# Folding the gate, up, q and k biases into the weights on the chip, with a single last tile

## The edit

A normalised row sums to zero over its 256 columns. So if x + 1 is multiplied instead of x, a weight matrix whose column means were replaced by bias / 256 yields x W + b. The kernel now adds the bias / 256 to each raw gate/up weight (and q/k weight) and takes off the column mean: TensorE computes minus the mean with a matrix of -1/256 and adds the bias by a selecting matrix, VectorE adds the result to the raw weights before ScalarE and GpSimd split them. The copies of the transposed rows add 1. The 176 bias matmuls ahead of gate, up, q and k go; those of down and of the output projection stay, with the selecting matrix in place of the ones. The biases no longer go through DRAM: they are loaded three times into rows of one buffer, and the three bf16 parts are made there, ahead of the first normalisation. Since the sorted pairs fill at most 71 tiles, the last step works on one tile instead of two.

```diff
+FULL = T * TOPK // P + E - 1
+def halves(s):
+    return min(2, FULL - 2 * s) if isinstance(s, int) else 2
...
-                    for at, n, col in ((0, 32, B_UP), (32, 16, B_DN), (48, 2, B_QK), (50, 2, B_QK + H), (52, 2, B_O)):
-                        sp.dma_start(bias_dram[:, col:col + P * n].rearrange("k (p c) -> p k c", p=P),
-                                     bparts[:, :, at:at + n]).then_inc(bias_stored, 16)
...
-            sp.dma_start(biases[0:3, :], bias_dram[:, :]).then_inc(bias_ready, 16)
...
-                    for u in range(2):
+                    for u in range(halves(s)):
                         pool.indirect_dma_start(xg[:, k, u, :], None, xn_dram[n],
...
+            act.wait_ge(bias_zeroed, 1)
+            for q in (0, Q32, Q64):
+                act.dma_start(bstage[q:q + E, 0:F], bup).then_inc(bias_loaded, 16)
+                act.dma_start(bstage[q:q + E, F:NB], bdn).then_inc(bias_loaded, 16)
+                for src, at in ((bq, 0), (bk, H), (bo, F)):
+                    act.dma_start(bstage[q + E:q + E + 1, at:at + H],
+                                  src.rearrange("(a o) -> a o", a=1)).then_inc(bias_loaded, 16)
-            def high_up(e, b, k):
-                act.wait_ge(raw_loaded[b], 32 * (k + 1))
+            def high_up(e, b):
+                act.wait_ge(folded, e + 1)
...
+                    nc.scalar.activation(xT[0][:, b, 0:n],
+                                         ps[:, b, :].rearrange("p (u c t) -> p u c t", u=2, c=KC)[:, 0:n], ACT.Copy, bias=1.0).then_inc(l.x_hi, 1)
...
+            def column_means(e, b, k):
+                pe.wait_ge(raw_loaded[b], 32 * (k + 1))
+                o = ps[:, 2 + b, :]
+                for c in range(KC):
+                    nc.tensor.matmul(o, mean_w[:, :], raw[:, b, c * F:(c + 1) * F], start=(c == 0), stop=False)
+                nc.tensor.matmul(o, select[:, bass.ds(e, 1), :].rearrange("p a m -> p (a m)"), biases[:, 0:F],
+                                 start=False, stop=True).then_inc(fold_ps, 1)
+            def first_norm(g, j, it):
+                b, static = j % 2, isinstance(g, int)
+                if static and g == 1:
+                    pe.wait_ge(bias_split, 1)
+                if b:
+                    column_means(it * 2 + j // 2, j // 2, it)
+                if not (static and g == NG - 1):
+                    xn_transpose(L[0], g + 1, 1 - b)
+                logits(L[0], g, b)
...
-                    bias(o, e * F + B_UP, F)
                     for c in range(KC):
...
-                    up(s, b, 1, e[1])
+                    if halves(s) == 2:
+                        up(s, b, 1, e[1])
...
-                    bias(o, B_QK, 2 * H)
...
             def split_biases():
+                dve.wait_ge(bias_loaded, 16 * 15)
+                up = bstage[:, 0:F].rearrange("p (f c) -> p f c", c=2)
+                st.done(v.tensor_scalar(up[:, :, 1], up[:, :, 1], shift, None, ALU.add))
+                st.done(v.tensor_single_scalar(bstage[:, 0:F], bstage[:, 0:F], 1.0 / H, ALU.mult))
+                st.done(v.tensor_copy(biases[:, :], bstage))
+                st.done(v.tensor_tensor(bres, bstage, biases[:, :], ALU.subtract))
+                for q in (Q32, Q64):
+                    st.done(v.tensor_copy(biases[q:q + 32, :], bres[q:q + 32]))
+                st.done(v.tensor_tensor(bres[Q64:Q64 + 32], bres[Q64:Q64 + 32], biases[Q64:Q64 + 32, :], ALU.subtract))
+                v.tensor_copy(biases[Q64:Q64 + 32, :], bres[Q64:Q64 + 32]).then_inc(bias_split, 1)
+            def fold(e, b):
+                dve.wait_ge(fold_ps, e + 1)
+                w = raw[:, b, 0:KC * F].rearrange("p (c f) -> p c f", c=KC)
+                v.tensor_tensor(w, w, ps[:, 2 + b, None, :].to_broadcast([P, KC, F]), ALU.add).then_inc(folded, 1)
...
             def ln_step(g, j, it):
+                if static and g == 0:
+                    split_biases()
...
+                if b:
+                    fold(it * 2 + j // 2, j // 2)
...
+                if n == 0:
+                    fold(E, 0)
```

More of the change, by code:

```diff
@@ L46 @@
 NCONST = C_E + E
[L49 to L52, removed]
+NB = F + H
+Q32, Q64 = 32, 64
 WORK = 8192
+def halves(s):
+    return min(2, FULL - 2 * s) if isinstance(s, int) else 2
 def wait(eng, sem, n):
@@ L148, in build @@
         q_dram = scratch("q_dram", [P, NT, H])
-        bias_dram = scratch("bias_dram", [3, NB], BF16)
         xs = sb("xs", [P, NT, H], F32)
@@ L157, in build @@
         biases = sb("biases", [P, NB], BF16)
+        select = sb("select", [P, E + 1, P], BF16)
+        mean_w = sb("mean_w", [P, P], F32)
         xT = [sb(f"xT_{h}", [P, 2, 2, KC, P], F32R) for h in ("hi", "lo")]
@@ L227, in build @@
         qin = area(3136, 4, 2, H)
[L228 to L231, removed]
+        iint = area(6208, 256, dt=I32)
+        bstage = area(6464, NB)
+        bres = area(7232, NB)
         x_loaded = [sem(f"x_loaded{c}") for c in range(4)]
@@ L240, in build @@
         raw_lo = sem("raw_lo")
+        fold_ps = sem("fold_ps")
+        folded = sem("folded")
         bias_loaded = sem("bias_loaded")
         bias_split = sem("bias_split")
-        bias_stored = sem("bias_stored")
-        bias_ready = sem("bias_ready")
         bias_zeroed = sem("bias_zeroed")
@@ L337, in store_xn @@
                     load_x(g + 1)
-                if static and g == 3:
-                    sp.wait_ge(bias_split, 1)
-                    for at, n, col in ((0, 32, B_UP), (32, 16, B_DN), (48, 2, B_QK), (50, 2, B_QK + H), (52, 2, B_O)):
-                        sp.dma_start(bias_dram[:, col:col + P * n].rearrange("k (p c) -> p k c", p=P),
-                                     bparts[:, :, at:at + n]).then_inc(bias_stored, 16)
                 if static and g == NG - 1:
@@ L353, in _ @@
             stages(sp, store_xn)
-            sp.wait_ge(bias_stored, 16 * 5)
-            sp.wait_ge(bias_zeroed, 1)
-            sp.dma_start(biases[0:3, :], bias_dram[:, :]).then_inc(bias_ready, 16)
             def wait_scattered(n):
                 for k in range(RING):
-                    sp.wait_ge(L[n].scattered[k], 32 * (NP // RING))
+                    sp.wait_ge(L[n].scattered[k], 16 * sum(halves(s) for s in range(k, NP, RING)))
             wait_scattered(0)
@@ L422, in make_iotas @@
                     st.done(nc.gpsimd.tensor_copy(dst[:, :, :], iint[:, 0:n * 2].rearrange("p (a b) -> p a b", b=2)))
+            nc.gpsimd.memset(bstage, 0.0).then_inc(bias_zeroed, 1)
             make_iotas()
-            nc.gpsimd.memset(biases[:, :], 0.0).then_inc(bias_zeroed, 1)
             pool.sem_inc(iotas_made, 1)
@@ L570, in first_norm @@
                 if j % 2:
-                    high_up(it * 2 + j // 2, j // 2, it)
+                    high_up(it * 2 + j // 2, j // 2)
             stages(act, first_norm)
@@ L574, in _ @@
             logits_out(L[0], NG - 1, 1)
-            act.wait_ge(raw_loaded[0], 32 * (E // 2 + 1))
+            act.wait_ge(folded, E + 1)
             nc.scalar.activation(qk_w[0][:, :, :], raw[:, 0, 0:KC * 2 * H].rearrange("p (c f) -> p c f", c=KC),
@@ L595, in x_hi @@
                     act.wait_ge(l.x_T, s + 1)
-                    nc.scalar.activation(xT[0][:, b], ps[:, b, :].rearrange("p (u c t) -> p u c t", u=2, c=KC),
-                                         ACT.Copy).then_inc(l.x_hi, 1)
+                    n = halves(s)
+                    nc.scalar.activation(xT[0][:, b, 0:n],
+                                         ps[:, b, :].rearrange("p (u c t) -> p u c t", u=2, c=KC)[:, 0:n], ACT.Copy, bias=1.0).then_inc(l.x_hi, 1)
                 def a_hi(s, b):
@@ L601, in a_hi @@
                     wait(act, l.y_ps, s - 1)
-                    nc.scalar.activation(aTb[b][0], ps[:, 6, :].rearrange("p (u c t) -> p u c t", u=2, c=KC),
-                                         ACT.Copy).then_inc(l.a_hi, 1)
+                    n = halves(s)
+                    nc.scalar.activation(aTb[b][0][:, 0:n],
+                                         ps[:, 6, :].rearrange("p (u c t) -> p u c t", u=2, c=KC)[:, 0:n], ACT.Copy).then_inc(l.a_hi, 1)
                 def half_glu(s, b, u):
@@ L615, in y_out @@
                     wait(act, l.scattered[k], 32 * rounds)
-                    nc.scalar.activation(ysb[:, k], ps[:, 7, :].rearrange("p (u h) -> p u h", u=2),
+                    n = halves(s)
+                    nc.scalar.activation(ysb[:, k, 0:n], ps[:, 7, :].rearrange("p (u h) -> p u h", u=2)[:, 0:n],
                                          ACT.Copy).then_inc(l.y_sb, 1)
@@ L624, in step @@
                     a_hi(s - 1, 1 - b)
-                    half_glu(s, b, 1)
+                    if halves(s) == 2:
+                        half_glu(s, b, 1)
                     if not (isinstance(s, int) and s < 2):
@@ L653, in xT_high @@
                 nc.scalar.activation(xT[0][:, b], ps[:, b, :].rearrange("p (u c t) -> p u c t", u=2, c=KC),
-                                     ACT.Copy).then_inc(A.x_hi, 1)
```

(80 more changed lines are left out.)

## What the kernel has to compute

```python
def _layernorm(x, axis=-1, eps=1e-05):
    m = jnp.mean(x, axis=axis, keepdims=True)
    v = jnp.var(x, axis=axis, keepdims=True)
    return (x - m) / jnp.sqrt(v + eps)
# experts, E = 8, K = 2, H = I = 256
    top_vals, top_idx = jax.lax.top_k(x @ router_weight, K)
    scores = jax.nn.softmax(top_vals, axis=-1)
    gu = jnp.einsum('th,ehf->tef', x, gate_up_proj) + gate_up_proj_bias
    gate, up = jnp.minimum(gu[..., ::2], LIMIT), jnp.clip(gu[..., 1::2], -LIMIT, LIMIT)
    act = (up + 1.0) * gate * jax.nn.sigmoid(gate * ALPHA)
    down = jnp.einsum('tei,eih->teh', act, down_proj) + down_proj_bias
    out = jnp.einsum('te,teh->th', w, down)       # w: scores at the chosen experts
# attention, 16 heads of 16
    q = x @ Wq + bq; k = x @ Wk + bk; v = x @ Wv + bv      # rotary on q and k
    ctx = (q k^T / 4) v                                    # no softmax
    return ctx @ Wo + bo
# the block
    x = x + 0.5 * ffn(_layernorm(x))
    x = x + attn(_layernorm(x))
    x = x + 0.5 * ffn(_layernorm(x))
```

## The kernel as it stood

| what | before |
|---|---|
| time, median of 3 runs | 830.42 us (830.36 to 833.16) |
| the profiled execution's own time | 830.51 us |
| its span | 828.7 us |
| busy TensorE / VectorE / ScalarE / GpSimd | 641.5 / 496.0 / 308.0 / 416.5 us |
| granted TensorE clock, mean | 0.921 of full speed |

### Profiler output for the unedited kernel

How to read it: one execution, slowest core, us unless ns; L and a number is a source line. 1 busy time by engine, 2 the same in 40 slices (tenths; PEclk the granted TensorE clock), 3 DMA queues, 4 the chain that set the end, 5 groups by cost and what they waited for, 6 DMA issues and landing times.

```text
span 828.7 us, 13891 instructions
## 1 busy us (share of the span) xinstructions
PE 641.5 (77%) x3902; PEld 541.2 (65%) x3903; DVE 496.0 (60%) x1094; ACT 308.0 (37%) x646; POOL 416.5 (50%) x419
## 2 busy tenths in 40 slices
PE   2384359999999997377777799925999999999800
PEld 2384238888888886255555589913888888888700
DVE  5466935545445552599998268784555455554358
ACT  2253224444444443144444234322444444444300
POOL 5256054777777754066766410004577777776400
PEclk9999969999999999599999779956999999999955
DMA  8453022222222230423331334201222222222169
GB/s 306 141 182 126 1 70 65 91 84 88 94 88 92 88 78 28 153 76 115 114 101 39 102 100 156 89 0 53 75 86 83 92 91 88 88 89 78 45 238 369
DMA packets 40955, 85.81 MB, mean 104 GB/s; under 512 B 10046, under 2 KB 17235, under 8 KB 40406
## 3 DMA queue, kind: packets, MB, share of 16 engines
q1 hardware_dynamic: 19688, 41.29, 14.7%
q0 software_dynamic: 13856, 35.69, 13.9%
q10 hardware_dynamic: 7376, 8.42, 2.8%
HBM read 51.76 MB, written 35.69 MB: 106 GB/s over the span
## 4 chain that ended last, share of the span: by engine, by line
PE 61%; DVE 20%; issue 7%; DMA 6%; POOL 2%; ACT 2%; SPq 1%; DVEq 1%; POOLq 0%; ACTq 0%
PE ps L749 14%; PE ps L750 13%; PE ps L751 13%; PE ps L741 10%; PE ps L745 7%; DVE xs L1221 5%; DVE work L1041 2%; DMA work<-y_dram 2%; DVE bst L1025 2%; PE ps L767 2%; DMA xn_dram<-work 2%; DVE work L1248 1%; DVE work L1249 1%; DVE work L1156 1%; DVE xT_lo L1237 1%
## 5 line engine op out<-in xcount | busy, mean ns | idle before, releaser
L460 POOL DMA_INDIRECT work<-xn_dram,gidx x144 | 148.9, 1034 | 154.9 <-DVEq L1172 111.2
L468 POOL DMA_INDIRECT y_dram<-work,sidx x144 | 144.6, 1004 | 108.9 <-ACT work L616 61.7
L741 PE MATMUL ps<-cst,work 128*128 128x128 f32 x832 | 137.8, 292 | 78.9 <-DVE work L1041 62.2
L741 PEld LDWEIGHTS ps<-cst,work 128*128 128x128 f32 x832 | 105.2, 150 | 97.6 <-DVE work L1041 58.0
L749 PE MATMUL ps<-up_hi,xT_hi 128*128 x288 | 142.5, 495 | 0.0
L745 PE MATMUL ps<-biases,ones 128*128 (+2 forms) x352 | 118.5, 337 | 22.7 <-DVE xT_lo L1237 15.5
L1189 DVE TENSOR_SCALAR work<-ps 128x256 f32<-128x256 f32 x144 | 61.2, 425 | 102.6 <-ACT work L609 102.6
L750 PE MATMUL ps<-up_lo,xT_hi 128*128 x288 | 114.2, 397 | 0.0
L751 PE MATMUL ps<-up_hi,xT_lo 128*128 x288 | 113.9, 396 | 0.0
L1177 DVE TENSOR_TENSOR xT_lo<-ps,xT_hi 128x512 fp32r<-128x512 f32 x72 | 49.8, 692 | 97.9 <-ACT xT_hi L596 97.9
L609 ACT ACTIVATE work<-ps 128x256 f32<-128x256 f32 x144 | 55.4, 385 | 142.0 <-PE ps L751 142.0
(11 more groups left out here) (143 smaller groups left out, 1316.2 us busy)
## 6 DMA issues: line engine op xcount, KB each, us to landing
work<-y_dram SPq DMA_DIRECT2D x32, 512.0 KB, 4.0
xs<-L_attn_x SPq DMA_DIRECT2D x4, 1024.0 KB, 6.1
work<-L_ffn_gate_up_proj SPq DMA_DIRECT2D x8, 512.0 KB, 3.8
xn_dram<-work SPq DMA_DIRECT2D x16, 256.0 KB, 3.4
q_dram<-work ACTq DMA_DIRECT2D x16, 256.0 KB, 2.9
work<-q_dram SPq DMA_DIRECT2D x16, 256.0 KB, 2.6
xn_dram<-work ACTq DMA_DIRECT2D x16, 256.0 KB, 2.0
out<-xs SPq DMA_DIRECT2D x16, 256.0 KB, 5.4
```

The lines of the kernel that those rows point to most:

```text
L460: pool.indirect_dma_start(xg[:, k, u, :], None, xn_dram[n], bass.IndirectOffsetOnAxis(ap=gidx[:, 2 * s + u:2 * s + u + 1], axis=0)).then_i ...
L468: pool.indirect_dma_start(y_dram[n], bass.IndirectOffsetOnAxis(ap=sidx[:, 2 * s + u:2 * s + u + 1], axis=0), ysb[:, k, u, :], None, bounds ...
L741: ins = nc.tensor.transpose(ps[:, bank, k:k + P], src[:, u, c * P:(c + 1) * P], ident)
```

## Timing with the edit

Run time went up by 0.51%.

The changed kernel takes 835.72 us (833.82 to 837.85, 10 runs) against 830.82 us for the kernel before (10 runs): ratio 1.0051, 95% interval 1.0036 to 1.0066. It is slower by half a per cent. The profiled execution took 835.7 us with a span of 833.9 us, against a span of 828.7 us before.

What follows compares the result with a forecast made beforehand. TensorE was taken to set the pace in the two expert stages, with GpSimd next at about the same step. 830.4 - 29 (bias products) - 7 (last tile) + 5 (opening and routing) = 799 us, 787 to 813 in 8 of 10 cases.

Steps and rivals of the forecast that it cites:

- The bias products of gate and up: Both expert stages: two fewer per step save 0.43 us, 5.77 to 5.34 us; 15.5 us a layer, 29 us for both.
- The single last tile: End of each expert stage: six weight products, one scatter and half a down product go, about 3.5 us a layer, 7 in all.
- The q and k biases: q/k pass: VectorE is the limit there, so the bias removed saves nothing.
- The late first normalisation: Opening: splitting biases before the first normalisation costs some 6 us, partly hidden by VectorE's 10.52 us wait behind a store.
- The step that failed: Opening and routing: nine folds of 1.4 us each lie mostly inside waits; opening and routing together put at +5 us.
- strongest way to the other side: GpSimd's queue already sets the expert step, saving nothing; bias loads and folds add 15 us: about 838 us; slower overall 0.03.

## Afterwards

### Why the prediction was wrong

The main cause of the measured outcome: folding the biases into nine weight matrices lengthened the first norm pass by more than the two expert stages saved. With the column means and folds left out the kernel took 0.9511 of the time of the kernel before on the same chip (792.06 us against 833.19), and with them 1.0051, so they cost 5.4% or 45 us; the two expert stages together had saved 38.0 us.

- **The bias products of gate and up** were said to be worth 0.43 us a step, bringing the step from 5.77 to 5.34 us, with GpSimd's gathers and scatters at the same pace. Right: the step is 5.34 us in the trace after. Thirty-six times 0.43 us are 15.5 us a stage.
- **The single last tile** was put at 3.5 us a layer. The expert stages lost 19.6 and 18.4 us, so 4.1 and 2.9 us are left for it after the shorter steps. No run took it alone; the size agrees.
- **The q and k biases** were said to save nothing, since VectorE sets that pass. From the load of the first layer's rows to the second layer's first gather is 234.3 us after, 234.7 us before; that stage holds more than the q and k pass, but it agrees.
- **The late first normalisation** was put at some 6 us for the split, partly hidden behind the wait for a store. Its own working, eight passes over 768 columns at 692 ns for 512, comes to 8.3 us and not 6; the passes are not all that wide, and the split took 5.1 us (12.77 to 17.91 us), behind a wait of 4.5 us for the bias loads. Most of that was hidden in the end: with the split one step later the first reciprocal came 8.2 us earlier, the routing only 2.8 us, and the kernel gained 3.6 us.
- **The step that failed** is the sentence that the nine folds, 1.4 us each, lie "mostly inside waits", which gave +5 us for opening and routing together; they measured +43.0 us. The price of VectorE's own fold was near (1.22 us). Two things were left out of it. First, the column means on TensorE had no term in the sum at all: two fp32 matmuls of 512 columns for each of the nine weight matrices, 3.5 to 3.8 us in the timeline. With these alone left out the kernel took 808.81 us, by the ratios 28.7 us less. The trace before held a price: two fp32 matmuls of 256 columns in the middle of attention took 1.72 us there, so twice the columns make 3.4 us, as an estimate. Its row, in the chain that ended last before:

```profile
477.75 1.72 PE ps L962 x4
```

- **The second thing left out**: idle time was taken for room. VectorE and TensorE were idle in turns, each waiting for the other, and a new wait from VectorE back to TensorE closed the loop: normalise, transpose, router matmuls, column means, fold, normalise again, 10.9 to 13.4 us for every two steps of two tiles, in which VectorE waits 45.9 us in all. With the column means one step earlier in TensorE's stream, and not one instruction fewer, the kernel took 802.99 us and that wait fell to 10.7 us. So most of the 45 us is no fixed price of the work: 34 us of it went by the move. Part of these 34 us can be the clock, since TensorE ran more often at its faster level there: its busy time up to the first gather was 66.0 us in place of 81.7.
- The **strongest way to the other side** was named as the folds and bias loads holding up the opening by 15 us together with no gain in the experts, 838 us. The time was nearly that by luck, and the reason only half right: the opening alone did it, with 43 us, against the full gain in the experts.
- **What did not cause it:** TensorE's clock. The mean granted clock fell from 0.921 to 0.86, most of it in the opening, where the rows of before say 1.00. But the four transposes of a step, which take 0.60 us at 2.4 GHz (at 303.68 us, at a granted clock of 1.00 from 300 to 310 us), took 1.09 to 1.12 us at all sixteen places in the opening before, and after at twelve of sixteen, with 0.66 us at the other four. So the opening before ran at the 1.2 GHz level throughout, whatever its rows say, and the opening after mostly. The Trainium skill, in "TensorE: Matmul & The Clock Gate", Part 1, calls the slow level the default that activity releases. The trace agrees in part: behind column means and a wait the next four transposes took 0.66 us at four places, the one at 56.35 us among them, but 1.11 to 1.12 us at three others (78.45, 89.73 and 103.14 us).

Four transposes in the chain of before, and two places in the timeline after:

```profile
64.19 1.11 PE ps L741 x4
```

```profile
56.35 0.66 PE L744 MATMUL ps<-cst,work 128*128 128x128 f32 x4 [2.16 <-DVE work L1070]
...
58.71 1.12 PE L744 MATMUL ps<-cst,work 128*128 128x128 f32 x4 [0.87 <-DVE work L1070]
```

What stays open: how the 17 us that were left with the column means out of the folds divide between the folds' own 1.2 us each and the order of TensorE's stream, how much of the 34 us won by the move is the faster clock, and what the single last tile is worth alone.

### What to carry to other kernels

Work moved from a loop to its preparation has to be priced on every engine that it touches there, by a row of the same data type, and a preparation that runs once can cost more (45 us here) than it saves in 72 steps (31 us, without the last tile). Idle time on two engines that wait for each other is not room: before a wait from one in-order stream to another is added, follow the loop that it closes, and put the producer's work ahead of the wait that makes its engine idle. Here, with the column means one step earlier in TensorE's stream, that was a change of two conditions, and it turned a loss of 0.5% into a gain of 3.6%.

### What the runs showed of the hardware

A matmul of two fp32 operands stands in the trace as two records (36 for the 18 matmuls of the column means). Two such matmuls of 512 columns took 3.5 to 3.8 us in the changed kernel, where the granted clock was mostly at the 1.2 GHz level (0.50 from 75 to 109 us), beside 0.4 to 0.6 us for the bf16 matmul of 512 columns that follows them. With the column means one step earlier they took 1.96 us at 26.90 us, between transposes that took 0.66 us, the 2.4 GHz level.

Two normalisations on VectorE mostly take 0.73 us together, yet a single one can take 2.5 us where GpSimd subtracts at the same time, in both kernels alike. In the timeline after:

```profile
44.95 2.53 DVE L1070 TENSOR_SCALAR work<-xs,sbmv,small 128x256 f32 x1
44.98 2.34 POOL L428 TENSOR_TENSOR up_lo<-work,up_hi 128x1024 fp32r<-128x1024 f32 x1 [9.75 <-ACT dn_hi L528]
```

The normalisation ends with the subtraction (47.48 and 47.32 us). The Trainium skill, in "SBUF — State Buffer", section "SBUF: two separate sides", tells of a port pair that GpSimd and some VectorE instructions share, and that the one which starts first holds for its whole instruction. This row agrees with the holding, with 2.53 us beside the 0.41 us that is the median of one normalisation. It does not show who gets the pair: by the trace VectorE started 0.03 us ahead and was still the one that waited.
